# Opening of a four-layer graph network: lo products behind hi products, roots of the last rows taken together, value weight loaded on a second queue

**Profiler page.** How to read it: one execution, slowest core, us unless ns; L and a number is a source line. 1 busy time by engine, 2 the same in 40 slices (tenths; PEclk the granted TensorE clock), 3 DMA queues, 4 the chain that set the end, 5 groups by cost and what they waited for, 6 DMA issues and landing times.

```text
span 350.0 us, 8393 instructions; the slowest of 8 cores (349.3 to 350.0 us)
## 1 busy us (share of the span) xinstructions
PE 338.9 (97%) x3496; PEld 291.9 (83%) x3496; DVE 257.0 (73%) x585; ACT 163.5 (47%) x283; POOL 136.3 (39%) x171
## 2 busy tenths in 40 slices
PE   7899999999999999999999999999999999999994
PEld 6787889877987897897889879889889878887874
DVE  4895989998258444068969988966789888692395
ACT  3243764494148550581260473434543243764373
POOL 5550892830063101001201632234179374563871
PEclk9999999999999999999999999999999999999999
DMA  6920793000066850000000000150000000000102
GB/s 162 309 57 2 218 321 49 6 2 2 0 146 90 234 174 0 0 2 2 2 1 2 0 3 2 31 174 2 0 2 0 2 2 1 2 2 25 68 3 92
DMA packets 8101, 19.16 MB, mean 55 GB/s; under 512 B 1792, under 2 KB 4224, under 8 KB 8064
## 3 DMA queue, kind: packets, MB, share of 16 engines
q1 hardware_dynamic: 7920, 18.56, 19.5%
q10 hardware_dynamic: 144, 0.07, 0.1%
HBM read 17.05 MB, written 1.57 MB: 53 GB/s over the span
## 4 chain that ended last, share of the span: by engine, by line
PE 84%; DVE 6%; ACT 5%; issue 2%; POOL 1%; DMA 1%; DVEq 0%
PE banks L68 61%; PE banks L1196 3%; PE banks L2774 3%; PE banks L1179 3%; PE banks L1171 3%; PE banks L2005 2%; PE banks L2030 2%; PE banks L2692 2%; PE banks L1144 1%; PE banks L2704 1%; PE banks L1977 1%; PE banks L1229 1%; DMA x<-in_opening 1%; ACT l_h L2307 1%; ACT xa L2341 1%
## 5 line engine op out<-in xcount | busy, mean ns | idle before, releaser
L68 PE MATMUL banks<-w_hi,hT_hi 128*128 128x384 f32 x132 | 46.3, 351 | 0.0
L68 PE MATMUL banks<-w_hi,hT_lo 128*128 128x384 f32 x132 | 44.4, 336 | 0.0
L68 PE MATMUL banks<-w_lo,hT_hi 128*128 128x384 f32 x132 | 44.2, 335 | 0.0
L68 PE MATMUL banks<-hT_hi,w_hi 128*128 128x512 f32 x90 | 36.3, 403 | 0.6 <-DVE hT_lo L807 0.6
L68 PE MATMUL banks<-hT_hi,w_lo 128*128 128x512 f32 x90 | 35.3, 392 | 0.0
L68 PE MATMUL banks<-hT_lo,w_hi 128*128 128x512 f32 x90 | 35.1, 390 | 0.0
L68 PE MATMUL banks<-w_hi,l_hT_hi 128*128 128x384 f32 x96 | 33.4, 348 | 0.0
L68 PE MATMUL banks<-w_hi,l_hT_lo 128*128 128x384 f32 x96 | 32.2, 336 | 0.0
L68 PE MATMUL banks<-w_lo,l_hT_hi 128*128 128x384 f32 x96 | 32.1, 335 | 0.0
L356 POOL TENSOR_TENSOR l_s_d<-l_s_b,l_mx 128x768 f32<-128x768 f32 x16 | 23.5, 1476 | 20.0 <-DVE l_mx L840 18.4
L1622 POOL TENSOR_TENSOR l_c_root<-l_c_mv,l_half 128x2 f32<-128x2 f32 x8 | 5.6, 696 | 62.1 <-DVE l_c_mv L1823 62.1
(11 more groups left out here) (278 smaller groups left out, 868.7 us busy)
## 6 DMA issues: line engine op xcount, KB each, us to landing
out_x<-x SPq DMA_DIRECT2D x7, 192.0 KB, 2.2
w_raw<-in_L_gnn_Wq SPq DMA_DIRECT2D x2, 576.0 KB, 4.1
w_raw<-in_L_gnn_Wk SPq DMA_DIRECT2D x2, 576.0 KB, 5.8
w_raw<-in_L_gnn_W_left SPq DMA_DIRECT2D x2, 576.0 KB, 6.5
w_raw<-in_L_gnn_W_right SPq DMA_DIRECT2D x2, 576.0 KB, 8.2
w_raw<-in_L_gnn_W_lin SPq DMA_DIRECT2D x2, 576.0 KB, 9.7
w_raw<-in_L_gnn_Wl SPq DMA_DIRECT2D x2, 576.0 KB, 6.9
w_raw<-in_L_gnn_Wr SPq DMA_DIRECT2D x2, 576.0 KB, 8.9
```

The lines of the kernel that those rows point to most:

```text
L68: last = nc.tensor.matmul(out, lhs[a](c), rhs[b](c), start=(m == 0), stop=(m == n - 1))
```

**Starting point.**

- time, median of 3: 352.12 us
- lowest: 351.93 us
- profiled execution: time / span of its slowest core: 351.76 / 350.0 us
- spans of the 8 cores: 349.3 to 350.0 us
- PE busy: 338.9 us (97%)
- DVE busy: 257.0 us (73%)
- ACT busy: 163.5 us (47%)
- POOL busy: 136.3 us (39%)
- chain that ended last, by engine: PE 84%, DVE 6%, ACT 5%, issue 2%, POOL 1%, DMA 1%

**Task.**

```python
h = jnp.maximum(_layernorm(x, axis=-1), 0.0)
q = (h @ Wq.T).reshape(B, N, 12, 32)
k = (h @ Wk.T).reshape(B, N, 12, 32)
v = (h @ Wv.T + bv).reshape(B, N, 12, 32)
a = jnp.einsum('bnhd,bmhd->bhnm', q, k) * 384 ** -0.5 + adj[:, None]
o = jnp.einsum('bhnm,bmhd->bnhd', softmax(a), v).reshape(B, N, 384)
x = x + o @ Wo.T + bo
```

**Modification.** The two transfers of the value weight are issued by ScalarE's queue at the start of its program instead of by SyncE's queue between the rows. TensorE's value products take the hi part of the weight first (`first_values`) and the lo part in a function of its own (`first_rests`), for the first two tiles after both tiles' hi products; a warm-up matmul behind the second transposes is gone. The first query product takes its six matmuls with the hi part of the weight first (`first_queries`), and the second query product comes before the first key product, on ScalarE as well. VectorE takes the variances of tiles 2 and 3 before it normalises either, and the lo part of the value weight's first third later. The query weight's cast moves from GpSimd to ScalarE, and GpSimd waits for all four roots before its memsets. A semaphore is renamed and its counts follow.

```diff
@@ GpSimd: the roots and the query weight
             value_lo(1)
             first_roots(2)
             first_roots(3)
-            pool.wait_ge(w_in[0], 16)
-            nc.gpsimd.tensor_copy(w_hi[:, 0], raw[:, 0]).then_inc(query_hi_set, 1)
-            pool.wait_ge(query_hi_set, 1)
+            pool.wait_ge(rstd_set, TILES)
             blocks((1,))
             roots(1)
             pool.wait_ge(w_in[3], 16)
-            nc.gpsimd.tensor_copy(w_hi[:, 3], raw[:, 3]).then_inc(query_hi_set, 1)
-            pool.wait_ge(query_hi_set, 2)
+            nc.gpsimd.tensor_copy(w_hi[:, 3], raw[:, 3]).then_inc(out_hi_set, 1)
+            pool.wait_ge(out_hi_set, 1)
...
@@ ScalarE: after the eight parts of the first group
-            weights((1,))
+            weights((0, 1))
...
             queries(0, 0)
+            queries(0, 1)
             keys(0, 0)
-            queries(0, 1)
             normalise(1)
             keys(0, 1)
...
@@ VectorE: helper, then the order of the opening
-        def first_variances(p, n):
-
-            step.catch_up(n)
+        def first_variances(p):
+
+            step.catch_up()
             nc.vector.memset(pause[:], 0.0)
             step.done(nc.vector.bn_aggr(mv[:, p, :], stats[:, p, :]))
-            one = slice(p, p + 1)
-            nc.vector.tensor_scalar(var[:, one], mv[:, one, 1], LN_EPS, None, ALU.add).then_inc(var_set, 1)
+            some = slice(p, p + 1)
+            nc.vector.tensor_scalar(var[:, some], mv[:, some, 1], LN_EPS, None, ALU.add).then_inc(var_set, 1)
...
             row_sums(0)
-            first_variances(0, step.n)
+            first_variances(0)
             row_sums(1)
-            first_variances(1, step.n)
+            first_variances(1)
             first_rows(0)
             first_rows(1)
             first_lo(0, 0)
-            value_lo(0)
             first_lo(0, 1)
             first_lo(1, 0)
+            value_lo(0)
             first_lo(1, 1)
             row_sums(2)
-            first_variances(2, step.n)
+            first_variances(2)
+            row_sums(3)
+            first_variances(3)
+            first_rows(2)
             value_lo(2)
-            row_sums(3)
-            sums_of_3 = step.n
-            first_rows(2)
-            first_variances(3, sums_of_3)
+            first_rows(3)
             first_lo(2, 0)
-            first_rows(3)
             first_lo(2, 1)
             first_lo(3, 0)
             first_lo(3, 1)
...
@@ TensorE
+        def first_queries():
+
+            out, lhs, rhs = q_sums(0, 0), w_cols(Q, slice(0, P)), h_cols(slice(0, COLS))
+            pe.wait_ge(w_hi_set, 1)
+            for c in range(KC):
+                for y in range(2):
+                    nc.tensor.matmul(out, lhs[0](c), rhs[y](c), start=(c + y == 0), stop=False)
+            pe.wait_ge(w_lo_set, 1)
+            for c in range(KC):
+                ins = nc.tensor.matmul(out, lhs[1](c), rhs[0](c), start=False, stop=(c == KC - 1))
+            ins.then_inc(q_done, 1)
...
             lhs, rhs = h_cols(slice(t * P, (t + 1) * P)), w_cols(V, slice(0, D))
             pe.wait_ge(hT_set, PARTS * t + min(c, 1) + 1)
+            pe.wait_ge(*v_hi_set[c])
+            for x in range(2):
+                nc.tensor.matmul(v_sums(0, t)[:, 0:D], lhs[x](c), rhs[0](c), start=(c + x == 0), stop=False)
+
+        def first_rests(t, c):
+
+            lhs, rhs = h_cols(slice(t * P, (t + 1) * P)), w_cols(V, slice(0, D))
             pe.wait_ge(*v_lo_set[c])
-            for x, y in ((0, 0), (0, 1), (1, 0)):
-                ins = nc.tensor.matmul(v_sums(0, t)[:, 0:D], lhs[x](c), rhs[y](c), start=(c + x + y == 0),
-                                       stop=(c == KC - 1 and x == 1))
+            ins = nc.tensor.matmul(v_sums(0, t)[:, 0:D], lhs[0](c), rhs[1](c), start=False, stop=(c == KC - 1))
             if c == KC - 1:
                 ins.then_inc(v_done, 1)
 
                 nc.tensor.matmul(banks[:, 5, 0:P], ident[:], ident[:], start=True, stop=True)
...
             first_transposes(0)
             first_transposes(1)
-            nc.tensor.matmul(banks[:, 5, 0:P], ident[:], ident[:], start=True, stop=True)
             first_values(0, 0)
             first_values(1, 0)
+            first_rests(0, 0)
+            first_rests(1, 0)
             first_values(0, 1)
             first_values(1, 1)
+            first_rests(0, 1)
+            first_rests(1, 1)
             first_values(0, 2)
+            first_values(1, 2)
             first_transposes(2)
-            first_values(1, 2)
+            first_rests(0, 2)
+            first_rests(1, 2)
             first_transposes(3)
             for t in range(2, TILES):
                 for c in range(KC):
                     first_values(t, c)
-            pe.wait_ge(w_lo_set, 1)
-            queries(0, 0)
+                    first_rests(t, c)
+            first_queries()
+            queries(0, 1)
             pe.wait_ge(w_lo_set, 2)
             keys(0, 0)
-            queries(0, 1)
             keys(0, 1)
...
@@ the loads
-            def value_chunks(k, chunks, at):
-
-                sp.dma_start(shared["raw"][:, 2, chunks], a["opening"][:, at]).then_inc(shared["v_in"][k], 16)
-
             rows(0, slice(0, 1), slice(0, 1))
             rows(1, slice(1, 2), slice(1, 2))
-            value_chunks(0, slice(0, 1), slice(2, 3))
-            value_chunks(1, slice(1, KC), slice(3, 5))
             rows(2, slice(2, TILES), slice(5, 7))
             sp.wait_ge(shared["v_in"][1], 16)
             for s in range(2):
                     @block.sync
                     def _(sp):
                         first_loads(sp)
+
+                    @block.scalar
+                    def _(act):
+                        for k, (chunks, at) in enumerate(((slice(0, 1), slice(2, 3)), (slice(1, KC), slice(3, 5)))):
+                            nc.scalar.dma_start(shared["raw"][:, 2, chunks], a["opening"][:, at])\
+                                .then_inc(shared["v_in"][k], 16)
```

More of the change, by code:

```diff
@@ L227, in attention_phase @@
     v_lo_set = ((outer_lo_set, 1), (middle_lo_set, 1), (outer_lo_set, 2))
-    query_hi_set = sem("query_hi_set") if proj else None
+    out_hi_set = sem("out_hi_set") if proj else None
     out_lo_set = sem("out_lo_set") if proj else None
@@ L338, in _, with first_roots @@
         pool.wait_ge(zeroed, 1)
-        def first_roots(p):
-            pool.wait_ge(var_set, p + 1)
-            one = slice(p, p + 1)
-            nc.gpsimd.tensor_tensor(rstd[:, one], var[:, one], half[:, one], ALU.pow).then_inc(rstd_set, 1)
+        def first_roots(k):
+            pool.wait_ge(var_set, k + 1)
+            some = slice(k, k + 1)
+            nc.gpsimd.tensor_tensor(rstd[:, some], var[:, some], half[:, some], ALU.pow).then_inc(rstd_set, 1)
         def roots(i):
@@ L737, in weights @@
             for s in slots:
-                dve.wait_ge(*((query_hi_set, 1) if s == 0 else (w_hi_set, 1)))
+                dve.wait_ge(w_hi_set, s + 1)
                 nc.vector.tensor_tensor(w_lo[:, s], raw[:, s], w_hi[:, s].bitcast(F32), ALU.subtract)\
@@ L742, in next_weight @@
         def next_weight(s):
-            dve.wait_ge(w_hi_set, 1 + s + 1)
+            dve.wait_ge(w_hi_set, n_w + s + 1)
             nc.vector.tensor_tensor(w_lo[:, slot_of(s)], raw[:, s], w_hi[:, slot_of(s)].bitcast(F32), ALU.subtract)\
```

**Estimate beforehand.** From 13.3 us on TensorE, 97% busy, was taken to bound the kernel, so only the opening before it could win time. The sum -1.2 + 0.3 - 0.1, some -1.0 us of 352.1, gave 351.2 us, within 350.0 and 352.6.

**Effect.** Run time went up by 0.65%.

The changed kernel takes 354.47 us (median; the kernel before 352.14 us in the same series). The ratio is 1.0065, 95% interval 1.0053 to 1.0076: it is slower, by some 2.3 us.

A forecast was written before the change was run, and what follows sets the result against it.

The forecast's parts named there:

- I give back 0.3 us for a later first tile: Opening loads: value weights issued beside the rows share the DMA engines with them, so the first tile comes 0.3 us later.
- The last normalisation no longer runs beside GpSimd's cast, 0.8 us less: VectorE, last tile in the opening: with the query weight's cast off GpSimd, its normalisation is 0.8 us shorter.
- The last tile no longer waits for its root, 0.3 to 0.4 us less: VectorE, opening: the last tile's variance comes before the normalisations, which saves the wait for its root, 0.3 to 0.4 us.
- The load order gains back VectorE's wait of 0.18 us for the last rows: VectorE, opening: the last rows are issued earlier, so its wait of 0.18 us for them goes.
- The deferred lo products are worth nothing by themselves: TensorE, opening: lo products move behind hi ones, into time in which it waits for VectorE anyway; worth nothing.
- ScalarE's cast of the query weight is in time: ScalarE, opening: the added 1.2 us cast is done near 14.1 us, ahead of its products at about 15.6 us.
- What the opening wins or loses reaches the end: Whole kernel: whatever is won before the query products begin at 16.8 us should reach the end.
- the strongest way to the other side: Opening: both row tiles over 1 us late and GpSimd's memset slowing the last normalisation; 352.9 us, no separate chance given.

The follow-up runs named there:

- the rows first: The changed kernel, with ScalarE waiting for tile 1's rows before it issues the value weight's two transfers on its own queue; 353.47 us, ratio 1.0044.

**Why the prediction was wrong.**

The forecast was 351.2 us, 1 us faster; measured were 354.47 us, 2.3 us slower. The main cause is the load: with the value weight's two transfers (576 KB) on ScalarE's queue from the start, the second row tile (tile 1; they count from 0) is taken up at 7.04 us on the mean of the cores instead of 4.67. With those two transfers alone put back, the changed kernel took 352.00 us, a ratio of 0.9997 (0.9984 to 1.0010) to the kernel before.

- **"I give back 0.3 us for a later first tile."** This term of the sum failed, and it carries the sign: it measured 2.4 us. The first tile came 0.6 us later (3.60 to 4.22 us), but it was not the one to look at. The second tile, behind it in the same queue, came 2.4 us later, and VectorE, ScalarE and TensorE all stood for it. The profile before gave a hint: on its slowest core both row transfers had landed by 4.4 us, and GpSimd began to cast the first third of the weight as soon as it was there, at 6.5 us, so the weight came behind the rows and not among them. How much the rows lost went by what was in flight beside them: with 192 KB of weight on the other queue tile 1 was taken up at 5.21 us, with 576 KB at 7.04. It went by packets too, at the same bytes: with the 384 KB transfer cut into two of 192 KB, so with packets of half the size, tile 1 came at 6.38 us and the kernel took 353.87 us. The rows' packets have 1.5 KB (core 1 of the kernel before, up to 4 us: 313 of them with 0.48 MB) and those of the 384 KB transfer 3 KB (128 of them). From 4 to 6 us 84 packets with 0.12 MB went on SyncE's queue of the slowest core and 77 with 0.21 MB on ScalarE's, and tile 1 was taken up at 7.0 us on the mean while the weight was whole at 7.6. That the two queues take turns packet by packet fits these counts, and 6.38 against 7.04 us. The row of that cast in the kernel before:

```profile
6.50 0.54 POOL L384 CAST w_hi<-w_raw 128x384 fp32r<-128x384 f32 x1 [0.34 <-DMA w_raw<-in_opening]
```

- **The last normalisation no longer runs beside GpSimd's cast, 0.8 us less.** Wrong twice. GpSimd's 1.45 us memset came to stand where the cast had been, and the normalisation took 1.68 to 1.82 us on all eight cores. And in the kernel before, the 1.27 us of the slowest core was not the rule: five of the eight cores had 0.47 or 0.48 us, as their cast began later, and the mean was 0.73 us. So this term was +1.05 us, not -0.8. With the loads put back and the memset held until the rows were normalised, it took 0.48 us and the first query product came at 15.81 us instead of 17.00.
- **The last tile no longer waits for its root, 0.3 to 0.4 us less.** Right in kind: from the normalisation of tile 1 to that of tile 3 it was 5.84 us before (6.48 to 12.32) and 5.19 us after (8.85 to 14.04), 0.65 us less; with the two transfers put back, 0.52 us less. But the root was only half of the wait. On all eight cores of the kernel before, its idle time ahead of the last normalisation (0.44 to 0.78 us) ended with ScalarE's hi part of tile 2, whose lo part stood in front; on three cores the root had been there for 0.3 us when the normalisation began, on the other five it came at about the same time. The slowest core's row:

```profile
11.76 0.29 DVE L799 SCALAR_TENSOR_TENSOR hT_lo<-banks,hT_hi 128x128 fp32r<-128x128 f32 x1 [0.44 <-ACT hT_hi L509]
```

- **The load order gains back VectorE's wait of 0.18 us for the last rows.** That wait is gone in the kernel after, and it is worth nothing there, as the late tile 1 sets the pace.
- **The deferred lo products are worth nothing by themselves.** They were never tried alone. All of the new order together was worth nothing with early rows (352.00 against 352.14 us), but 1.5 us with late ones: the kernel before with the loads alone moved took 355.96 us, as its last normalisation stood behind a part that needs TensorE, whose granted clock was 0.50 from 10 to 14 us on the slowest core; how much of the 1.5 us is the clock is open.
- **ScalarE's cast of the query weight is in time.** It held: TensorE's waits have none for it in the changed kernel nor with the two transfers put back.
- **What the opening wins or loses reaches the end.** It held for the loss: the first query product came 2.8 us later on the mean, the first score product 2.7 us, the time grew by 2.3. It held for a gain on the mean core and not for the time. With the loads put back and the memset late the first query product came 0.8 us before that of the kernel before and the mean core's span was 0.9 us shorter, but the time was 351.70 us, ratio 0.9992 (0.9983 to 1.0002): on the slowest core the load of the second group's rows, landed at 20.9 us, then ends last. In the kernel before, VectorE had waited up to 1.17 us for this load on four of the eight cores, so the way to the end was not TensorE's alone.

The forecast had named the late rows and the slowed normalisation together as the strongest way to the other side, at 352.9 us. Both happened. It allowed both tiles just over 1 us, where the first lost 0.6 and the second 2.4.

**What to carry to other kernels.**

In this case a second queue brought no second set of DMA engines: from 4 to 6 us on the slowest core it had 51.6% of the time of the same 16 engines and the first queue 44.1%. They shared them nearly packet for packet (77 and 84), so that the queue with the larger packets got more bytes (0.21 against 0.12 MB). Put the transfer that the first computation waits for ahead of everything, and let the bulk follow it; when a transfer is moved, look at what lands second in the queue beside it, not first. Before a slow row is put into a sum as something to save, look at it on all cores, and at what will stand in the place of its neighbour.

**What the runs showed of the hardware.**

**VectorE's normalisation beside GpSimd's casts and its 1.45 us memset.** In the changed kernel on core 4 the memset ran from 14.56 to 16.01 us and the normalisation ended at 16.35; with the rows first, on core 3, from 12.38 to 13.83 and 14.16; in the kernel before, a cast from 11.90 to 13.04 and 13.26. Where VectorE's record began after GpSimd's, or less than 0.1 us before it, VectorE ended 0.20 to 0.35 us after GpSimd (on cores 0 and 4 of the kernel with the loads alone moved, after the memset that followed the cast), and took 0.58 to 1.82 us by how much of the other was still to run, where it takes 0.48 us alone. So it was held, not slowed in proportion. Where it began 0.11 us or more ahead of a cast, it kept its 0.48 us and the cast ended last: on core 5 of the kernel before, the normalisation of tile 1 ran from 6.11 to 6.59 us, and the cast that began at 6.22 took 0.73 us, where it takes 0.50 us alone, and ended 0.36 us after. Within 0.1 us the order of the records does not tell who waits: on core 4 of the changed kernel VectorE's begins 0.02 us before GpSimd's, on core 7 of the kernel with the loads put back 0.09 us before a cast (5.96 and 6.05 us), and VectorE waited.

**TensorE's clock after a wait.** In the changed kernel TensorE stood from 6.2 to 8.9 us for tile 1 (slowest core). Core 1 in stretches (us, busy (x instructions) by engine, PEclk, DMA share, GB/s):

```profile
6.00:8.00 2.00, 0.16 (x2) 0.00 (x0) 0.49 (x1) 0.00 (x0) 0.19 (x1) 1.00 0.75 238
8.00:10.00 2.00, 0.55 (x3) 0.31 (x3) 1.47 (x7) 0.60 (x2) 1.19 (x2) 0.84 0.26 58
10.00:12.00 2.00, 1.99 (x8) 1.86 (x9) 1.65 (x6) 1.33 (x4) 0.17 (x1) 0.50 1.04 267
12.00:14.00 2.00, 2.00 (x11) 2.00 (x11) 1.85 (x10) 0.15 (x1) 1.63 (x3) 0.80 0.81 277
14.00:16.00 2.00, 1.29 (x9) 0.95 (x7) 2.00 (x3) 0.60 (x2) 1.94 (x3) 1.00 0.83 170
```

The granted clock was 0.50 of full speed from 10 to 12 us; the value matmuls of this core started 0.32 us apart there:

```profile
11.03 0.52 PE L1153 MATMUL banks<-w_hi,hT_lo 128*128 128x384 f32 x1
11.35 0.52 PE L1153 MATMUL banks<-w_hi,hT_hi 128*128 128x384 f32 x1
11.67 0.52 PE L1153 MATMUL banks<-w_hi,hT_lo 128*128 128x384 f32 x1
```

In the kernel before they started 0.17 us apart, at a granted clock of 1.00 in every such stretch from 4 to 16 us of its slowest core. On core 4 of the changed kernel the column reads 1.00 throughout though its matmuls start 0.32 us apart as well, so the distance between starts is the safer reading. What the lower clock cost was not isolated. In the changed kernel the last transposes waited for VectorE, not for TensorE's matmuls, and between tile 1's landing and those transposes the slowest core's chain of waits has only this piece of TensorE:

```profile
10.04 0.49 PE banks L1114
```

So at twice the pace that chain would be shorter by 0.25 us at most, an estimate. With the loads alone moved, the 15 value matmuls that the last normalisation stood for took 4.55 us on the slowest core. On core 1 of the changed kernel the clock read 1.00 from 6 to 8 us, in TensorE's wait, and 0.84, 0.50 and 0.80 in the three stretches behind it; whether the wait lowered it was not tried.
